# A decoder layer on one core: two masks from 64 partitions each, two copies placed earlier, cross scores scaled in the keys, one bias matmul

### Which function is being tuned?

```python
x = layernorm(x + window_attention(x))   # 16 heads of 16, a row sees itself and the 63 rows before it
x = layernorm(x + cross_attention(x, ctx))
    # softmax(((x @ Wq + bq) @ (ctx @ Wk + bk).T) / sqrt(256)) @ (ctx @ Wv + bv)
x = layernorm(x + experts(x))
    # 32 experts of width 128, the best 4 of each row by sigmoid gates; relu between keys and values
```

### What does the change do?

The identity in bfloat16 becomes a matrix `pick_bf` whose lower and upper 64 rows each hold two identities side by side, so that 64 rows of the mask, which are the same in both halves, give all 128 rows of scores. The mask of group r is written from partitions 64r to 64r+63. ScalarE copies the turned x1 ahead of the exponentials of group 6 and VectorE copies `kt` ahead of the choice of experts. The factor of the cross scores moves into the keys and the bias; the bias of both row tiles is added by one matmul. VectorE's maximum of the cross scores is negated as it is written. The gates and row numbers of the rows to be scattered, and the wait for the scatter before, move from the choice of experts to the copies, behind the cross maximum.

```diff
         ident = sb("ident", [P, P])
-        ident_bf = sb("ident_bf", [P, P], BF16)
+        pick_bf = sb("pick_bf", [P, P], BF16)
         mask = sb("mask", [P, GP, P], BF16)
         mask0 = sb("mask0", [P, GP, WIN], BF16)
         earlier = sb("earlier", [P, P], BF16)
...
             link(pool.memset(ident[:], 0.0))
             pool.affine_select(out=ident[:], in_=ident[:], compare_op=ALU.not_equal, fill=1.0, base=0,
                                pattern=[[-1, P]], channel_multiplier=1).then_inc(ident_ready, 1)
-            link(pool.memset(ident_bf[:], 0.0))
-            link(pool.affine_select(out=ident_bf[:], in_=ident_bf[:], compare_op=ALU.not_equal, fill=1.0, base=0,
-                                    pattern=[[-1, P]], channel_multiplier=1))
+            link(pool.memset(pick_bf[:], 0.0))
+            for base in (-WIN, 0, WIN):
+                link(pool.affine_select(out=pick_bf[:], in_=pick_bf[:], compare_op=ALU.not_equal, fill=1.0, base=base,
+                                        pattern=[[-1, P]], channel_multiplier=1))
             link(pool.memset(vw[:], 0.0))
             link(pool.memset(mask[:], 0.0))
             link(pool.memset(mask0[:], 0.0))
...
                     pe.wait_ge(freed["k"], b + 1)
                 w(pe, exp_done, n + max(0 - SINCE[g], 1 - SINCE[g + 1]) + 1)
                 banks = [bank_s[BANK_AT[g]], bank_s[BANK_AT[g + 1]]]
-                for o in banks:
-                    pe.matmul(o[:, 0:GP * kw], ident_bf[:], (mask0 if qb == 0 else mask)[:].rearrange("p a j -> p (a j)"),
+                for r in range(2):
+                    f = slice(HK * r, HK * r + HK)
+                    pe.matmul(banks[r][:, 0:GP * kw], pick_bf[f, :], (mask0 if qb == 0 else mask)[f].rearrange("p a j -> p (a j)"),
                               start=True, stop=False, skip_group_check=True)
                 for c in range(DC):
                     for i in range(2):
...
                 pe.wait_ge(freed["x1t"], t1 + 1)
                 pe.wait_ge(k2b_step, 3)
                 o = job_bank["cs"]
+                pe.matmul(o[:, 0:TB * LK].rearrange("p (t k) -> p t k", t=TB), ones_f,
+                          k2b[:, bass.ds(t1 * LK, LK)].unsqueeze(1).broadcast_to([P, TB, LK]),
+                          start=True, stop=False, skip_group_check=True)
                 for t in range(TB):
-                    pe.matmul(o[:, t * LK:t * LK + LK], ones_f, k2b[:, bass.ds(t1 * LK, LK)], start=True, stop=False)
                     for k in range(DC):
                         last = pe.matmul(o[:, t * LK:t * LK + LK], x1t[:, k, t * P:t * P + P],
-                                         k2w[:, k, bass.ds(t1 * LK, LK)], start=False, stop=(k == DC - 1))
+                                         k2w[:, k, bass.ds(t1 * LK, LK)], start=False, stop=(k == DC - 1), skip_group_check=True)
                 last.then_inc(done["cs"], 1)
 
             def tail_p2t(t1):
...
 
                 if att:
                     probs_copy(b, 4)
-                    exps(b, 6)
                 if tail:
                     evict("x1t", t1, x1t[:].rearrange("p c s -> p (c s)"))
+                if att:
+                    exps(b, 6)
 
                 if att:
                     probs_copy(b, 5)
...
                     act.wait_ge(cneg_done, t1 + 1)
                     for t in range(TB):
                         ins = act.activation(p2[:, t, :], job_bank["cs"][:, t * LK:t * LK + LK], ACT.Exp,
-                                             bias=cneg[:, t:t + 1], scale=D ** -0.5, accum_out=csum[:, t:t + 1])
+                                             bias=cneg[:, t:t + 1], accum_out=csum[:, t:t + 1])
                     ins.then_inc(freed["cs"], 1)
                 if att:
                     probs_copy(b, 6)
...
                     dve.tensor_copy(wq_t[:].rearrange("p k d -> p (k d)"), bank[:]).then_inc(ctx_added, 1)
                 elif i < SETUP:
                     c, h = (i - 2 * DC - 1) // 2, (i - 2 * DC - 1) % 2
-                    dve.tensor_copy(k2w[:, c, h * HB * LK:(h + 1) * HB * LK], bank[:, 0:HB * LK]).then_inc(ctx_added, 1)
+                    dve.tensor_scalar(k2w[:, c, h * HB * LK:(h + 1) * HB * LK], bank[:, 0:HB * LK], D ** -0.5, None,
+                                      ALU.mult).then_inc(ctx_added, 1)
                 else:
                     n = 2 * (i - SETUP)
                     dve.tensor_tensor(out=v2[:, n:n + 2, :], in0=bank[0:LK, :].rearrange("k (n d) -> k n d", n=2),
...
 
                 dve.wait_ge(weights_in, 16 * (2 + DC))
                 dve.wait_ge(ctx_added, SETUP)
-                dve.memset(ones_f, 1.0).then_inc(k2b_step, 1)
+                dve.memset(ones_f, D ** -0.5).then_inc(k2b_step, 1)
                 dve.tensor_scalar(k2b[:], k2t[:, 0, :], bq_sb[:, 0:1], None, ALU.mult).then_inc(k2b_step, 1)
                 dve.wait_ge(k2b_step, 2)
                 dve.scalar_tensor_tensor(out=k2b[:], in0=k2t[:, 1, :], scalar=bq_sb[:, 1:2], in1=k2b[:],
...
 
             ln1 = Steps(dve, ln1_step, TB + 3)
             ln2 = Steps(dve, ln2_step, 2 * TB + 3)
-            tk = Steps(dve, topk_step, 10)
+            tk = Steps(dve, topk_step, 8)
             sl = Steps(dve, slot_step, 4)
 
             def statistics(steps, which, r, st, mv, buf):
...
 
             def cross_max(t1):
                 dve.wait_ge(done["cs"], t1 + 1)
-                dve.tensor_reduce(cmx[:], job_bank["cs"][:, 0:TB * LK].rearrange("p (t k) -> p t k", t=TB), AX.X,
-                                  ALU.max).then_inc(cmx_done, 1)
-                dve.wait_ge(cmx_done, t1 + 1)
-                dve.tensor_scalar(cneg[:], cmx[:], -(D ** -0.5), None, ALU.mult).then_inc(cneg_done, 1)
+                dve.tensor_reduce(cneg[:], job_bank["cs"][:, 0:TB * LK].rearrange("p (t k) -> p t k", t=TB), AX.X,
+                                  ALU.max, negate=True).then_inc(cneg_done, 1)
 
             def cross_residual(t1):
                 ln2.begin(t1)
...
 
             def copies(t2):
 
+                if not isinstance(t2, int) or t2 < B - 1:
+
+                    w(dve, scattered, t2 * (16 * TB * TOPK))
+                dve.tensor_scalar(xs_of(t2)[:, :, :, D + 1:D + 2], top_v[:, :, 0:TOPK].unsqueeze(3), 1.0 / SHARE, None, ALU.mult)\
+                    .then_inc(xs_step, 1)
+                dve.tensor_copy(xs_of(t2)[:, :, :, D:D + 1].bitcast(I32), row_id[:].unsqueeze(3)).then_inc(xs_step, 1)
+                dve.wait_ge(xs_step, t2 * 2 + 2)
+                dve.tensor_scalar(row_id[:], row_id[:], S * TOPK, None, ALU.add).then_inc(row_id_done, 1)
                 dve.wait_ge(x2_done, t2 * TB + TB)
                 for t in range(TB):
                     dve.tensor_copy(xs_of(t2)[:, t, :, 0:D], x2[:, t, :].unsqueeze(1).broadcast_to([P, TOPK, D])).then_inc(xs_done, 1)
...
                     dve.tensor_reduce(picked[:], onehot[:].rearrange("p (t k) e -> p t e k", t=TB), AX.X, ALU.add)\
                         .then_inc(picked_done, 1)
 
-                if not isinstance(t2, int) or t2 < B - 1:
-
-                    w(dve, scattered, t2 * (16 * TB * TOPK))
-                dve.tensor_scalar(xs_of(t2)[:, :, :, D + 1:D + 2], top_v[:, :, 0:TOPK].unsqueeze(3), 1.0 / SHARE, None, ALU.mult)\
-                    .then_inc(tk.sem, 1)
-                tk.n += 1
-                tk.link(dve.tensor_copy(xs_of(t2)[:, :, :, D:D + 1].bitcast(I32), row_id[:].unsqueeze(3)))
-                dve.tensor_scalar(row_id[:], row_id[:], S * TOPK, None, ALU.add).then_inc(row_id_done, 1)
                 tk.end()
 
             def rows(t2):
...
                     gather(b, 1)
                     invert(b, 6)
                     soft_max(b, 7)
+                if front:
+                    keep_k(b + 1)
                 if first:
                     for i in range(7, SETUP):
                         add_bias(i)
...
                 if late:
                     best_experts(t2)
 
-                if front:
-                    keep_k(b + 1)
                 if att:
                     invert(b, 7)
                 if tail:
```

More of the change, by code:

```diff
@@ L120, in decoder_layer @@
         spare_t = sb("spare_t", [P, DC, S])
-        cmx = sb("cmx", [P, TB])
         cneg = sb("cneg", [P, TB])
@@ L177, in decoder_layer @@
         row_id_done = sem("row_id_done")
-        cmx_done = sem("cmx_done")
         ln_done = [sem("ln1_log"), sem("ln2_log")]
@@ L202, in decoder_layer @@
         xs_done = sem("xs_done")
+        xs_step = sem("xs_step")
         cneg_done = sem("cneg_done")
```

### Where does the old version spend its time?

How to read it: one execution, slowest core, us unless ns; L and a number is a source line. 1 busy time by engine, 2 the same in 40 slices (tenths; PEclk the granted TensorE clock), 3 DMA queues, 4 the chain that set the end, 5 groups by cost and what they waited for, 6 DMA issues and landing times.

```text
span 479.3 us, 11286 instructions
## 1 busy us (share of the span) xinstructions
PE 361.0 (75%) x3313; PEld 284.1 (59%) x3313; DVE 297.5 (62%) x850; ACT 235.2 (49%) x908; POOL 227.0 (47%) x254
## 2 busy tenths in 40 slices
PE   5799899998989899898887641099889989890000
PEld 4557656677767777676665521099777778780000
DVE  2424453468677787777755657068777777771396
ACT  2264564575867757766662110246455545440026
POOL 7121231123745637365473444427777777777000
PEclk9799999999999999999995655589999999996555
DMA  6412315114463353625351111355665665630894
GB/s 172 107 45 54 126 47 153 35 47 143 122 166 100 103 162 103 170 66 151 115 185 58 68 56 55 111 145 178 180 197 176 189 186 170 196 104 0 330 406 141
DMA packets 60840, 63.71 MB, mean 133 GB/s; under 512 B 16425, under 2 KB 53638, under 8 KB 60811
## 3 DMA queue, kind: packets, MB, share of 16 engines
q1 hardware_dynamic: 53131, 46.48, 33.5%
q0 software_dynamic: 7680, 16.87, 9.8%
HBM read 35.94 MB, written 27.36 MB: 132 GB/s over the span
## 4 chain that ended last, share of the span: by engine, by line
PE 40%; DVE 16%; issue 15%; DMA 11%; POOL 9%; ACT 5%; SPq 2%; POOLq 1%; DVEq 0%; ACTq 0%
PE bank_m L656 5%; POOL parts L571 5%; PE bank_s L679 4%; PE bank_t L689 4%; PE bank_m L647 4%; ACT pb L973 3%; POOL rows L533 3%; PE bank_m L948 3%; PE bank_o L706 2%; PE bank_s L928 2%; DMA keys_sb<-parts 2%; PE bank_s L670 2%; DMA rows<-xs,slot 2%; PE bank_m L766 2%; DMA parts<-qx,xs 2%
## 5 line engine op out<-in xcount | busy, mean ns | idle before, releaser
L523 POOL TENSOR_TENSOR pb<-pb,rs 128x512 f32<-128x512 f32 (+1 forms) x64 | 59.7, 933 | 135.7 <-DVE rs L1183 135.5
L973 ACT ACTIVATE pb<-bank_s,mx 128x128 f32<-128x128 f32 (+1 forms) x256 | 87.2, 356 | 28.1 <-DVE mx L1176 26.0
L533 POOL DMA_INDIRECT rows<-xs,slot x56 | 55.6, 994 | 26.9 <-issue 13.9
L982 ACT ACTIVATE pt<-bank_t 128x512 f32<-128x512 f32 (+1 forms) x64 | 38.3, 598 | 42.5 <-PE bank_t L689 42.5
L571 POOL DMA_INDIRECT parts<-qx,xs x48 | 47.3, 986 | 14.6 <-issue 13.1
L973 ACT ACTIVATION_READ_ACCUMULATOR pb<-bank_s,mx 128x1 f32 x256 | 53.1, 207 | 0.0
L1176 DVE TENSOR_REDUCE mx<-bank_s 128x4 f32<-128x512 f32 (+1 forms) x64 | 38.9, 610 | 7.5 <-PE bank_s L679 6.7
L689 PE MATMUL bank_t<-ident,pb 128*128 128x128 f32 (+1 forms) x256 | 42.3, 290 | 1.6 <-issue 0.9
L679 PEld LDWEIGHTS bank_s<-kt,qx 64*128 64x128 f32 x512 | 32.9, 195 | 13.2 <-issue 12.3
L1092 ACT ACTIVATE xt<-keys_sb 128x256 f32 x48 | 19.6, 408 | 42.6 <-PE bank_t L939 30.8
L679 PE MATMUL bank_s<-kt,qx 64*128 64x128 f32 (+1 forms) x512 | 38.9, 292 | 0.8 <-DMA qx<-qt 0.8
(11 more groups left out here) (206 smaller groups left out, 809.6 us busy)
## 6 DMA issues: line engine op xcount, KB each, us to landing
xs<-rows SPq DMA_DIRECT2D x48, 129.0 KB, 2.4
rows<-pad_rows SPq DMA_DIRECT2D x8, 516.0 KB, 7.0
keys_sb<-in_L_ffn_keys SPq DMA_DIRECT2D x16, 256.0 KB, 3.2
values_sb<-in_L_ffn_values SPq DMA_DIRECT2D x8, 512.0 KB, 6.0
keys_sb<-parts SPq DMA_DIRECT2D x8, 512.0 KB, 6.8
values_sb<-parts SPq DMA_DIRECT2D x8, 512.0 KB, 13.0
xg<-rows SPq DMA_DIRECT2D x24, 129.0 KB
wqkv_sb<-rows SPq DMA_DIRECT2D x24, 129.0 KB
```

What stands on the lines that cost most here:

```text
L523: pool.tensor_tensor(out=p3, in0=p3, in1=rs[u][:].unsqueeze(2).broadcast_to([P, GP, kw]), op=ALU.mult)\
L533: pool.indirect_dma_start(rows_dram, bass.IndirectOffsetOnAxis(ap=slot_of(b)[:, n:n + 1], axis=0), xs_of(b)[:, t, k, :], None).then_inc(sc ...
L973: ins = act.activation(pb[u][:, f], bank_s[u][:, f], ACT.Exp, bias=mx[u][:, a:a + 1], accum_out=rsum[u][:, a:a + 1])
L982: act.activation(pt[g % 2][0:kw, :], bank_t[0:kw, :], ACT.Copy).then_inc(pt_done, 1)
```

### What were the times without the change?

| | before |
|---|---|
| time, median of 3 runs | 482.78 us (480.84 to 483.55) |
| time of the profiled execution | 481.01 us |
| its span | 479.3 us |
| TensorE busy | 361.0 us (75%) |
| VectorE busy | 297.5 us (62%) |
| ScalarE busy | 235.2 us (49%) |
| GpSimd busy | 227.0 us (47%) |
| TensorE, VectorE, ScalarE, GpSimd busy from 190 to 230 us | 35.52, 29.46, 26.84, 20.35 us |
| granted TensorE clock, 70 to 230, 230 to 270, 270 to 300 us | 1.00, 0.74, 0.52 |

### What did the forecast say?

The prediction took TensorE to set the pace of the steady rounds. It put the savings at some 20 us, with about 0.55 reaching the end: 482.8 - 11.3 = 471.5 us, range 464 to 478.

### Faster or slower?

| | before | after |
|---|---|---|
| time, median of 4 runs each | 481.81 us (480.67 to 483.55) | 467.48 us (466.88 to 468.06) |
| time of the profiled execution | 481.01 us | 466.88 us |
| its span | 479.3 us | 465.1 us |

What follows compares the result with a forecast made beforehand.

Steps and rivals of the forecast that it cites:

- TensorE sets the pace: Steady rounds: TensorE, busy 35.52 of 40 us, bounds them; a microsecond less of matmuls or waits shortens a round by a good part.
- Masks, 7 us: Score blocks: a pair of half-height masks runs side by side in about 0.38 us instead of 0.60; 32 pairs make 7 us.
- Turned x1, 6 to 7 us: ScalarE's earlier copy fits into 1.36 us idle before the exponentials, ending most of TensorE's 7.4 us wait in seven rounds.
- Keys, 2.5 us: TensorE's 5.1 us of waits for kt, counted half because the rank matmuls behind wait for picked, 0.7 us later.
- The cross part, 1 to 2 us: Last full round: the cross maximum comes ahead of VectorE's 2.50 us wait for the scatter, gaining 1 to 2 us.
- one bias matmul instead of two: Bias of the cross scores: saves a weight load and its fill, about 0.3 us in eight rounds.
- The multiply for cneg, 0.90 us: VectorE's 0.90 us multiply leaves the path to the cross softmax, which counts where the pipeline drains.
- share of 0.55: About 0.55 of the summed savings should reach the end, since the softmax chain through VectorE, ScalarE and GpSimd ends more waits.
- The feared other side: Half masks do not overlap, group 6 exponentials slip behind the copy, waits only move: about 485 us; slower given 0.04.

### Why was the prediction right, and where its steps were not?

The forecast was 471.5 us, 11.3 less than the 482.8 known then, in a range of 464 to 478; the kernel took 467.48 us, 14.3 less than the 481.81 measured with it (ratio 0.9699, 0.9662 to 0.9737). The direction and the range hold; several terms behind them do not, and that the total came close is in part luck, since terms that were too high and too low made up for each other.

**The main cause.** The change shortens TensorE's list (half-height masks), places two copies earlier (keys and turned x1), and shortens the way to the cross softmax through VectorE (the cross part: one bias matmul, the factor in the keys, a maximum that is negated as it is written, the small writes and the wait for the scatter behind that maximum). The largest share is the cross part: masks and copies without it took 476.69 us (ratio 0.9890), so adding it brought 9.2 of the 14.3 us, and adding it to the two copies alone brought some 9.5 (484.76 to 475.31 us). The masks and the copies pay only beside other parts: half-height masks alone took 481.09 us against 481.40 (ratio 0.9992), the two copies alone 484.76 us (1.0049), both together 476.69 us. With only the masks taken out of the whole change it took 475.31 us (0.9849). The cross part alone, and with the masks alone, was not run.

Why the parts depend on each other is read from the traces. What the masks alone won in the first three rounds (3.6 us) they lost in the middle ones (0.6 us left at the end of them): TensorE's longest wait grew there from 1.1 to 1.5 us, and its granted clock fell from 1.00 to 0.50 three times between 130 and 230 us, four times with masks and copies together; with the masks alone a round with a fall took 30.2 us instead of 28.4. With the whole change no wait of a middle round is above 1.0 us and the clock stays at 1.00 from 26 to 246 us. That a wait brings the fall is how the traces read, not a proof. In the four kernels with long waits in the middle rounds (masks alone, copies alone, both, and the whole change with its x1 copy put back), 18 waits of 1.4 to 1.8 us stand between 90 and 230 us; during 11 of them or within 2 us behind them the clock fell, behind seven it did not, and it never fell in that stretch in the kernel before and in the changed one, whose waits there are 1.3 us at most. But it also fell at 237 us in the kernel before, behind a wait of 0.85 us, and in the first round of the kernel with its masks put back, where none was above 0.8 us. The Trainium skill, "TensorE: Matmul & The Clock Gate", Part 1, says that the clock follows how busy the array has been and has the two states 1.2 and 2.4 GHz. The traces agree on the two states: the records show 0.50 and 1.00, and the value projection took 3.58 us in one kernel's fall against 1.89.

**What bounds the rounds.** It was said that TensorE sets the pace, so that a microsecond off its list shortens a round by a good part of it. That holds for the first three rounds: they won 3.6, 1.6 and 1.2 us, where four score blocks save 4 x 0.41 = 1.6 us a round and the first round had a kt wait of 2.0 us on top. In the middle rounds it fails. A middle round undisturbed by the clock took 28.5 us before, 28.4 with the masks alone, 28.6 with the copies alone, and 28.0 with the whole change, with its masks put back at full height, and with its x1 copy put back. A second loop, the scores' maxima, exponentials and sums and the work of the cross part through VectorE and ScalarE, is nearly as long: the chain that ended last runs through it without TensorE in the undisturbed round with the masks alone, 28.4 us, and in two middle rounds after the whole change, 28.0 us each. Only kernels with the cross part are at 28.0; nothing else moved the middle rounds. High busy time of one engine (35.52 of 40 us) did not show how near the next bound was. And a round is 28.5 us long, not 20; that misreading did not enter the sum, which counted blocks and waits.

**Masks, 7 us.** A pair was taken to need 0.22 us less, by streaming side by side, and that is right (0.39 us for the pair instead of 0.60). But a block saved 0.41 us, 1.62 to 1.21. What was missed is the change of row height: with full-height masks of half the columns, which stream as long as the side-by-side pair (0.38 us), a block still took 1.41 us. The Trainium skill, "TensorEngine Tiling (Array Packing)", Key Properties, states that changing the tiling mode drains TensorE; the trace agrees in so far as the weight loads of the scores stand idle behind 128-row masks, 0.42 us with all columns and 0.21 us with half of them, and not behind 64-row ones. As this idle time grows with the columns, it is not the price of the change alone; that is at most the 0.20 us between 1.41 and 1.21. In the other direction, not all 32 blocks counted: the masks alone won 3.6 us in the first three rounds, as much as nine blocks, nothing in the middle ones, and 0.8 us behind them. Put back in the whole change they cost 7.8 us, near the 7 of the forecast, but by luck: two of the four runs took 477.5 us, the profiled one of them with a clock fall in the first round, and the fastest, 471.06 us, was only 3.6 us over the changed kernel.

**Turned x1, 6 to 7 us.** The copy did fit into ScalarE's idle time, and the wait fell from 7.4 to 0.7 us. But with the copy put back, the kernel took 469.34 us, only 1.9 more, of which one fall of the clock explains 1.6 (29.7 against 28.0 us in that round). This term was counted some three times too high: in the middle rounds the wait had used slack, and over the whole span TensorE now waits longer for p2t, the turned cross probabilities (5.0 us), for the scaled window probabilities (4.6) and for att_t (4.3) instead.

**Keys, 2.5 us.** About right, but nearly all of it is the first round: the copy of kt no longer stands behind the setup of the cross keys, and with the two copies alone that round was 2.3 us shorter (30.7 instead of 33.0).

**The cross part, 1 to 2 us and little more.** The step that was mis-sized most, since the part brought 9.2 us. Where the pipeline drains, from the last copy of the queries to the first expert weight, the four kernels without it (the kernel before, masks alone, copies alone, both) took 90.4, 89.6, 91.0 and 89.9 us, the four with it (masks put back, the same over half of their columns, the changed kernel, x1 copy put back) 86.1, 85.7, 85.3 and 84.7: some 5 us. In the last full round the cross softmax starts 8.5 instead of 12.4 us after the last masks, and VectorE's copy of att_t, which comes behind it, is 2.2 us earlier; besides, all four kernels without the cross part had the clock down at least once between 222 and 242 us, and of those with it none (one had it down from 242). The two shares are not told apart. The other 4 to 5 us came in the middle rounds: there the part took 0.4 to 0.5 us off the loop through VectorE and ScalarE, and with masks and copies in place it is what keeps the wait for the cross softmax short: 1.8 us at longest without it, 0.5 us with it. That part of its worth, a shorter second loop and no falls of the clock, was not in the sum at all. What the one bias matmul instead of two (0.3 us in the forecast) is worth was not measured apart.

**The multiply for cneg, 0.90 us.** It left the path of the cross softmax (ScalarE's waits for cneg fell from 23.1 to 10.2 us), but not VectorE's list: the small write of the gates then ran beside GpSimd's scaling and grew from 0.16 to 1.03 us. The Trainium skill, "SBUF — State Buffer", Who interferes with whom, says that a VectorE tensor_scalar in a two-port mode and a GpSimd instruction exclude each other for the whole instruction. The trace agrees for both. Before, the multiply took 0.90 us where GpSimd's scaling of 1.04 us had begun 0.17 us ahead of it, and 0.17 us in the one round with no such scaling beside it; after, the write took 1.03 us in five rounds right behind that scaling, and 0.17 us or less in the three where it did not begin within it.

**The sum and the share of 0.55.** The terms, 7, 6 to 7, 2.5, 0.3 and 1 to 2 us, add up to 16.8 to 18.8 us, not to some 20, so that a share of 0.55 gives 9 to 10 us and not 11.3. The share that reached the end came out at 14.3 of 17.8 us, 0.8; as the terms themselves were off, it means little. The feared other side, masks that don't overlap and waits that only move, happened in part: with the copies alone the waits did move, and the kernel took 0.5% longer. In the whole change it did not.

### What carries over to other kernels?

When the busiest engine's list is shortened, look at once for the longest single wait that is left in it and for the loop that is next in length: the masks won nothing alone and the copies lost, but each was worth several microseconds once the other parts stood, and testing these two one by one would have thrown both away. Price a saving by stage, with the period of a round before and after, not by adding up waits: here the same saved block was worth 0.41 us in the first rounds and nothing in the middle ones. Before small matmuls on half of the rows, write what goes ahead of them on the same halves too.

### What was not expected of the hardware?

- With waits of 1.4 to 1.8 us in a stretch TensorE's clock often, but not always, fell to 0.50 for 3 to 8 us though it was busy for most of each round (11 of 18 such waits; 3 falls between 130 and 230 us with the masks alone, 4 with masks and copies). Such a fall cost a round some 1.5 to 1.8 us.
- Whether it falls can differ from run to run of one kernel: all but the masks took 471.06 us in one run, at a mean clock of 0.891, and 477.50 in another, at 0.881. The whole change, with 0.886 to 0.890, stayed within 1.2 us.
- A VectorE write of 8 numbers a partition took 1.03 us each time it started 0.05 us after a GpSimd instruction of 1.04 us, and 0.16 to 0.17 us elsewhere.
